# The output bias of three attention stages, moved from TensorE's accumulators to the residual rows

**Profiler page.** One profiled execution on the slowest core, in us unless ns is written; L12 is line 12 of the kernel. 1 busy time (PEld: TensorE's weight loads), 2 busy tenths in 40 slices (PEclk: granted clock), 3 DMA queues, 4 the chain that ended last, 5 costly groups with the idle time before them and its releaser, 6 DMA issues. The chain is left out here.

```text
span 4773.7 us, 49541 instructions
## 1 busy us (share of the span) xinstructions
PE 3822.6 (80%) x15318; PEld 2371.0 (50%) x15334; DVE 2689.7 (56%) x5959; ACT 1596.7 (33%) x3986; POOL 166.9 (3%) x231
## 2 busy tenths in 40 slices
PE   6770766664998999989979976677668888899998
PEld 4440432222665666656655543344445545555555
DVE  4549358886776776767733346767535522223322
ACT  3331122233554545545511112256524411111111
POOL 0000000001000000000000000000000000000000
PEclk8875887776999999999989988778888878799999
DMA  1000010000000000000000000000000020000000
GB/s 51 0 0 20 8 71 0 0 0 35 1 1 2 1 1 1 1 1 36 15 26 1 0 18 0 0 21 0 1 24 0 0 93 0 0 0 1 0 1 18
DMA packets 9911, 53.91 MB, mean 11 GB/s; under 512 B 4180, under 2 KB 4581, under 8 KB 7272
## 3 DMA queue, kind: packets, MB, share of 16 engines
q1 hardware_dynamic: 9560, 49.23, 2.7%
q10 hardware_dynamic: 144, 2.10, 0.1%
HBM read 49.23 MB, written 2.10 MB: 11 GB/s over the span
## 5 line engine op out<-in xcount | busy, mean ns | idle before, releaser
L586 PE MATMUL bank<-x_cols,arena 128*128 128x512 f32 x1408 | 643.0, 600 | 17.4 <-DVE arena L677 13.5
L586 PEld LDWEIGHTS bank<-x_cols,arena 128*128 128x128 f32 x1408 | 268.5, 193 | 286.6 <-issue 262.3
L3052 PE MATMUL bank<-arena 128*128 128x512 f32 x768 | 367.8, 602 | 47.3 <-DVE arena L3356 26.9
L677 DVE TENSOR_TENSOR arena<-arena,bank 128x512 f32<-128x512 f32 x176 | 121.2, 689 | 497.6 <-PE bank L595 497.4
L639 ACT ACTIVATE arena<-bank 128x512 f32<-128x512 f32 x176 | 105.0, 598 | 780.2 <-PE bank L586 780.2
L616 PE MATMUL bank<-arena 128*128 128x256 f32 x1408 | 332.3, 378 | 0.0
L616 PEld LDWEIGHTS bank<-arena 128*128 128x128 f32 x1408 | 267.0, 190 | 90.4 <-issue 57.0
L1465 PE MATMUL bank<-arena,ident 128*128 128x512 f32 x256 | 170.8, 802 | 136.8 <-DVE arena L1615 136.7
L3121 PE MATMUL bank<-arena,xs 128*128 128x256 f32 x1024 | 248.7, 386 | 0.4 <-DVE xs L3326 0.3
L3224 ACT ACTIVATE arena<-bank,arena 128x128 f32<-128x128 f32 x512 | 181.3, 367 | 192.2 <-DVE arena L3386 192.2
L3062 PE MATMUL bank<-arena 128*128 128x512 f32 x384 | 203.1, 611 | 45.9 <-ACT arena L3213 35.3
(11 more groups left out here) (433 smaller groups left out, 7180.5 us busy)
## 6 DMA issues: line engine op xcount, KB each, us to landing
arena<-in_L1x_wproj SPq DMA_DIRECT2D x1, 4096.0 KB, 11.9
arena<-in_L_wg SPq DMA_DIRECT2D x1, 3584.0 KB
arena<-in_L_wu SPq DMA_DIRECT2D x1, 3584.0 KB
arena<-in_L_wd SPq DMA_DIRECT2D x1, 3584.0 KB
arena<-in_L_w SPq DMA_DIRECT2D x3, 768.0 KB
arena<-in_ctx ACTq DMA_DIRECT2D x1, 2048.0 KB, 12.3
x_rows<-in_x SPq DMA_DIRECT2D x1, 2048.0 KB, 12.1
arena<-in_L_ffn_proj SPq DMA_DIRECT2D x2, 1024.0 KB
```

The costliest lines, as they stand in the source:

```text
L586: last = nc.tensor.matmul(c.bank[bank + q % 2][:, :], weight[:, k, lo:lo + P], c.xT[:, k, g * GT:(g + 1) * GT], start=k == 0, stop=k == DC ...
L677: nc.vector.tensor_tensor(h[:, q % 2, :], au[:, q % 2, :], c.bank[4][:, :], ALU.mult)\
L3052: last = nc.tensor.matmul(c.bank[m % 2][:, :], w[:, k, :], src[:, k, :], start=k == 0, stop=k == DC - 1)
```

**Old kernel.**

- median of 3 runs: 4761.51 us (4760.37 to 4768.65)
- the profiled execution: time, span: 4775.41 us, 4773.7 us
- granted TensorE clock, mean: 0.875
- PE busy: 3822.6 us (80%), 15318 instructions
- DVE busy: 2689.7 us (56%)
- ACT busy: 1596.7 us (33%)
- POOL busy: 166.9 us (3%), 231 instructions

**Reference program.**

```python
y = attention(x) @ Wo + bo          # bo: one vector of 256
x = _layernorm(x + y)               # (x - m) / sqrt(v + eps) over the last axis
```

**Change tried.** In the three stages, the bias vector is loaded onto all 128 partitions instead of one. At the start of the stage GpSimd waits for the weights and adds the bias to the rows of x, in place, in four operations, one for each group. The one-row products are gone; the first output product into each bank starts the accumulation. VectorE waits for the group's biased rows ahead of the tail.

```diff
+    def pool_add_bias(self, pool, bias, biased):
+
+        c, nc = self.core, self.core.nc
+        for g in range(NG):
+            rows = c.x[:, g * GB:(g + 1) * GB, :]
+            nc.gpsimd.tensor_tensor(rows, rows, bias.unsqueeze(1).to_broadcast([P, GB, D]), ALU.add)\
+                .then_inc(biased, 1)
...
-    weights = c.weights((bo[0:1, :], t["L3a_bo"]), *((dst, t[f"L3a_{name}"]) for dst, name in (
+    weights = c.weights((bo, t["L3a_bo"].to_broadcast([P, 2 * D])), *((dst, t[f"L3a_{name}"]) for dst, name in (
...
             nc.gpsimd.tensor_copy(xg, c.xT[:, :, 0:GT]).then_inc(s["xg_ready"], 1)
+            pool.wait_ge(weights.loaded, weights.count)
+            tail.pool_add_bias(pool, bo[:, 0:D], s["biased"])
             with pool.Fori(0, NG) as g:
...
                 for h in range(PER):
-                    last = nc.tensor.matmul(tail.y_bank(i), oT[:, h, :], wo[:, h, :], start=False,
-                                            stop=h == PER - 1, skip_group_check=True)
+                    last = nc.tensor.matmul(tail.y_bank(i), oT[:, h, :], wo[:, h, :],
+                                            start=i % 2 == 0 and h == 0, stop=h == PER - 1,
+                                            skip_group_check=True)
...
                     if v == 2:
                         tail.pe_may_write(pe, g + n0)
                         c.alone(pe)
-                        for q in range(2):
-                            nc.tensor.matmul(c.bank[6 + q][:, :], c.ones[0:1, :], bo[0:1, :], start=True,
-                                             stop=False, skip_group_check=True)
...
+                dve.wait_ge(s["biased"], g + 1)
                 c.alone(dve)
                 link.restart()
                 tail.dve(dve, g, g + n0)
```

More of the change, by code:

```diff
@@ L2022, in causal_attention @@
         "mask", "xg_ready", "proj_ps", "q_copied", "kv_copied", "sc_ps", "neg_ready", "p_ready",
-        "pn_ready", "pt_ps", "pt_copied", "o_ps", "ot_copied", "out_ready", "chain")}
+        "pn_ready", "pt_ps", "pt_copied", "o_ps", "ot_copied", "out_ready", "biased", "chain")}
     n0 = tail.start()
@@ L2264, in linear_attention @@
         (wq, "Wq"), (wk, "Wk"), (wv, "Wv"), (wo, "Wo"), (bq, "bq"), (bk, "bk"), (wqf, "Wqf"), (wkf, "Wkf"),
-        (mask, "mask"), (bv[0:1, :], "bv"), (bo[0:1, :], "bo"))))
+        (mask, "mask"), (bv[0:1, :], "bv"))), (bo, t["L3x_bo"].to_broadcast([P, 2 * D])))
     following = yield weights
@@ L2268, in linear_attention @@
         "consts", "cg_ready", "qk_ps", "qk_copied", "v_ps", "v_copied", "qf_ps", "qf_copied",
-        "kf_ps", "kf_copied", "kv_ps", "kv_copied", "qkv_ps", "o_ready", "ot_ps", "ot_copied", "out_ready", "chain")}
+        "kf_ps", "kf_copied", "kv_ps", "kv_copied", "qkv_ps", "o_ready", "ot_ps", "ot_copied", "out_ready", "biased", "chain")}
     n0 = tail.start()
@@ L2368, in out @@
                 for k in range(DC):
-                    last = nc.tensor.matmul(tail.y_bank(i), oT[:, k, :], wo[:, k, :], start=False,
-                                            stop=k == DC - 1, skip_group_check=True)
+                    last = nc.tensor.matmul(tail.y_bank(i), oT[:, k, :], wo[:, k, :],
+                                            start=i % 2 == 0 and k == 0, stop=k == DC - 1,
+                                            skip_group_check=True)
                 last.then_inc(s["out_ready"], 1)
@@ L2506, in latent_attention @@
     weights = c.weights(*((dst, t[f"L2_{name}"]) for dst, name in (
-        (wq, "Wq"), (wv, "Wv"), (wo, "Wo"), (bq, "bq"), (bv, "bv"), (lat_in, "in"), (lat_out, "out"),
-        (bo[0:1, :], "bo"))))
+        (wq, "Wq"), (wv, "Wv"), (wo, "Wo"), (bq, "bq"), (bv, "bv"), (lat_in, "in"), (lat_out, "out"))),
+        (bo, t["L2_bo"].to_broadcast([P, 2 * D])))
     following = yield weights
@@ L2511, in latent_attention @@
         "q_ps", "q_copied", "lg_ps", "lg_copied", "d_ready", "e_ready", "w_ready", "wt_ps",
-        "wt_copied", "a_ps", "a_copied", "out_ready", "chain", "stand_ins")}
+        "wt_copied", "a_ps", "a_copied", "out_ready", "biased", "chain", "stand_ins")}
     n0 = tail.start()
@@ L2579, in _ @@
                         last = nc.tensor.matmul(tail.y_bank(i), aT[:, k, i * P:(i + 1) * P], wo[:, k, :],
-                                                start=False, stop=k == DC - 1, skip_group_check=True)
+                                                start=i % 2 == 0 and k == 0, stop=k == DC - 1,
+                                                skip_group_check=True)
                 last.then_inc(s["out_ready"], 1)
```

**After the run.** About level: a run takes 0.47% less time than it did.

| | before | after |
|---|---|---|
| median, six runs each | 4765.59 us (4760.37 to 4771.98) | 4744.23 us (4735.96 to 4745.67) |
| the profiled execution, time | 4775.41 us | 4744.26 us |

The ratio is 0.9953, 95% interval 0.9940 to 0.9966: about 21 us less. The two traces differ by 31.2 us of span, since the execution that was traced before lay 10 us above its median; the traces tell where time went, the medians how much.

What follows compares the result with a forecast made beforehand. TensorE's order of work was taken to decide in the three changed stages: 10.1 + 8.3 + 8.6 - 2 = 25 us saved, so 4761.5 becomes about 4736 us, range 4724 to 4752.

Steps and rivals of the forecast that it cites:

- All of the latent stage's 10.1 us of products are on the path: Latent stage: TensorE does the bias products while VectorE idles 41.6 us ahead of the residual additions, so 10.1 us are saved.
- All of the linear stage's 8.3 us are on the path: Linear stage: bias products open each group behind the last columns copy, everything else queues behind them; 8.3 us saved.
- The causal stage gives 8.6 us: Causal stage: products costing 15.1 us counted at the fast rate, 16 x 0.6 = 9.6 us, less about 1 us.
- GpSimd's additions cost 2 us: Start of each stage: four additions at 1,990 ns, 8 us a stage; nothing waits for them, 2 us taken off.
- Nothing else moves: The change acts in three of twelve stages only; VectorE's additions stay as they are; no term for other stages.
- The named way to the other side: Causal stage: without bias products the clock rises later, costing some 40 us, about 4775 us; slower by over 0.2%: 0.04.

**Why the forecast of the total held, and which of its steps did not.**

The change made the kernel 21 us faster (ratio 0.9953, 0.9940 to 0.9966), where 25 us had been forecast. The main cause is the one-row bias products that left TensorE's path, by two ways. In the latent attention stage, 18.6 us shorter in the traces, 7.5 us are the products' own time at full clock and 11.1 us are clock: while the one-row products ran TensorE fell to 1.2 GHz in ten of the twelve groups traced, and in the trace of before the 32 records of value products took 24.3 us instead of 14.4. This is shown by a kernel that kept all the products but let them use 128 rows of the array instead of one: its latent stage was 11.1 us shorter than before, and its products' 7.5 us longer, in sum over the four groups, than with the products gone.

Step by step:

- *All of the latent stage's 10.1 us of products are on the path.* The path was read rightly: VectorE's wait for TensorE ahead of the residual additions fell. The size was not: 18.6 us, since the forecast priced the products by their own duration and did not look at what the clock did to the products behind them. The row was in the trace of before: 24.3 us for 32 records of 512 columns, at a mean of 931 ns, where they take 592 at the higher level. The low stretches did not vanish from the stage, whose mean clock is 0.78 before and after: more of them fell on its query products, which took 26.5 us after and 22.4 before. One unchanged latent stage in three traces took 284.5 instead of 288.6 us, so a mean gain is somewhat less than 18.6.
- *All of the linear stage's 8.3 us are on the path.* Not all were: only 5.0 us were saved, and with this stage changed alone 1.7 us. This is the term that was too large. TensorE's idle time in the stage rose from 37.9 to 40.6 us, by 1.9 us in its wait for ScalarE's copy of the first group's queries and keys, which the bias products had filled, and by 0.8 us in its wait for the columns; this holds in both kernels. The rest is clock: TensorE's other work took 0.6 us longer in the changed kernel and 3.8 us longer with this stage changed alone, while the granted clock over the stage went from 0.79 to 0.78 and 0.77. The stage does better with more full-row work: with full-row bias products put back into the changed kernel's linear stage alone it took 274.5 us instead of 284.7, at a clock of 0.84 (the output of that kernel is off for a cause that is open; only its time is used).
- *The causal stage gives 8.6 us: the products at the fast rate, less 1 us for a wait that comes back.* It gave 8.9 in the changed kernel and 13.2 with this stage changed alone, so 9 to 13. The wait for the exponentials was there, 0.59 us in the group looked at. But the steady saving was 3.3 us a group, the products at the slow rate that they ran at: the idea that other slow work takes their place did not hold in six of the eight groups of the two runs, and did in one, which stayed at 1.2 GHz for 32 us and lost 3.7 us.
- *GpSimd's additions cost 2 us.* They took 2,356 ns each instead of 1,990, 9.3 us a stage, and lie off the path: without them the causal and linear stages were the same to a tenth of a microsecond, the latent one 2.7 us shorter, 1.4 of it in query products that ran slow in a kernel that never had the additions, too (6.70 us), and the kernel's 0.9938 (0.9922 to 0.9955) can't be told from 0.9953. The Trainium skill, page "GPSIMD Engine Reference", section "3.1 Elementwise — side-by-side cycle accounting", puts such an operation at 2.6 cycles an element, an estimate of 2.2 us for 1,024 elements at its 1.2 GHz; the rows' 2,356 ns agree with it better than the similar row that I had used.
- *Nothing else moves.* Missed: the context and ternary stages behind the latent one, untouched, took 4.7 us more. Their instruction counts are the same, and the granted clock of their first groups was lower (0.78 against 0.81, and 0.77 against 0.81). In the eight traces they have two lengths, 295.2 and 144.3 us behind the three latent stages with one-row products, 297.1 to 297.6 and 146.6 behind the five without. How the one leads to the other was not tried.
- *The named way to the other side, bias products that keep TensorE busy and so its clock up, for a loss of 40 us in the causal stage.* The products of one row did not do that: the mean granted clock over the causal stage was 0.82 with them and 0.82 and 0.83 without, and over the latent stage 0.78 both ways. Products of full rows in the same place did, 0.87 and 0.80: the kernel that only made them full-row was 37 us faster than before (0.9926, 0.9909 to 0.9943).

So the total was near by luck, because the misses offset each other: the latent stage 8.5 us better than forecast, the 2 us for the additions not spent, the linear stage 3 us worse, 4.7 us given back in stages that nobody touched. The traces' sum is 31 us and the medians' 21; the trace of before is of a run 10 us above its median, and one unchanged stage alone varies by 11 us from run to run.

The Trainium skill, page "TensorE: Matmul & The Clock Gate", section "What's actually happening", says that the clock is set by how busy TensorE has been recently. The traces agree that the clock follows TensorE's recent work, but not that being occupied is enough: in the causal stage it was busy for 28.9 of 32 us, mostly with products of 16 rows or onto 32 columns of the array and with transposes, at 1.2 GHz throughout; and during one-row products, issued without a gap, came a fall that full-row products in the same place did not bring.

**What to carry to other kernels.**

Price a TensorE product by what the granted clock does around it as well as by its own duration: look at the mean ns of the group just behind it, and compare it with the same form elsewhere. A bias by one row of ones is a poor product to have on a path; if it has to be there, the identity times a bias spread over 128 partitions took the same columns and was 37 us faster over this kernel. Products that run while TensorE would wait cost less than their duration: in the linear stage 2.7 of the 8.3 us came back as waits. Where the clock changes level inside a stage, judge a change by stage lengths over several traces, since a gain of a few microseconds in one stage can be lost in another that was not touched.

**What the runs showed of the hardware.**

- The granted clock fell during four one-row products of 512 columns in 10 of 12 groups of the latent stage, and in none of the 20 groups with no such product or with full-row ones. The value products right behind them took 5.2 to 6.7 us in the ten, 3.6 to 3.7 in all others.
- Busy is not the same as fast: in the causal stage 28.9 us of TensorE work in 32 us did not bring the clock above 1.2 GHz.
- TensorE work that was added shortened a stage: 8.4 us of full-row products in the linear stage, and 10.2 us less time.
- GpSimd's addition of 128x1024 float32 with a broadcast operand took 2,332 to 2,530 ns, whatever stage it stood in.
